# A four-layer kernel on one core: the scan's opening turns as pairs in two PSUM banks, z projected in its own turns, and attention's norm and first projections in one block

**Profiler page.** How to read it: one execution, slowest core, us unless ns; L and a number is a source line. 1 busy time by engine, 2 the same in 40 slices (tenths; PEclk the granted TensorE clock), 3 DMA queues, 4 the chain that set the end, 5 groups by cost and what they waited for, 6 DMA issues and landing times. The chain is left out here.

```text
span 2246.8 us, 28903 instructions
## 1 busy us (share of the span) xinstructions
PE 1921.2 (86%) x7500; PEld 817.6 (36%) x7500; DVE 1685.8 (75%) x2483; ACT 1242.4 (55%) x2578; POOL 988.4 (44%) x775
## 2 busy tenths in 40 slices
PE   5699999999999749938788888888898888888895
PEld 2244444344444225513233333332333333333342
DVE  5578678567766136666699989998999979999542
ACT  3165565655665623236677756665766665555353
POOL 1000000000000001121599989998899978777321
PEclk9699999999999869969899999999999999898998
DMA  5453353351450163012400040001300241110400
GB/s 155 71 91 69 61 91 64 67 90 40 74 88 15 24 186 83 1 61 89 174 29 29 28 174 29 28 28 60 139 28 28 85 183 43 38 34 29 126 24 19
DMA packets 105450, 155.72 MB, mean 69 GB/s; under 512 B 15118, under 2 KB 69134, under 8 KB 101087
## 3 DMA queue, kind: packets, MB, share of 16 engines
q1 hardware_dynamic: 105311, 154.08, 26.0%
HBM read 119.47 MB, written 34.08 MB: 68 GB/s over the span
## 5 line engine op out<-in xcount | busy, mean ns | idle before, releaser
L1719 POOL TENSOR_TENSOR hc<-hs,work 128x512 f32<-128x512 f32 x512 | 672.8, 1333 | 130.5 <-DVE hs L1908 118.1
L1385 PE MATMUL ps<-hc,identity 128*128 128x512 f32 x1024 | 547.6, 639 | 106.9 <-POOL hc L1719 100.4
L520 ACT ACTIVATE probs<-ps 128x512 f32<-128x512 f32 (+1 forms) x608 | 316.1, 577 | 241.3 <-PE ps L430 147.2
L1632 ACT ACTIVATE ps<-dts,na 128x512 f32<-128x512 f32 x512 | 346.1, 683 | 175.6 <-DVE hs L1908 173.3
L1385 PEld LDWEIGHTS ps<-hc,identity 128*128 128x128 f32 x1024 | 185.6, 197 | 430.9 <-POOL hc L1719 281.7
L1908 DVE TENSOR_TENSOR_SCAN hs<-ps,state,dbx 128x512 f32<-128x512 f32 x256 | 317.4, 1268 | 14.3 <-ACT ps L1632 11.8
L1908 DVE TENSOR_TENSOR_SCAN hs<-ps,dbx 128x512 f32<-128x512 f32 x256 | 304.3, 1209 | 13.5 <-ACT state L1586 5.6
L636 POOL TENSOR_TENSOR t_sin<-q_swap,cos_sin 128x512 f32<-128x512 f32 x32 | 41.6, 1301 | 613.0 <-DVE q_swap L557 613.0
L594 DVE TENSOR_REDUCE mx<-ps 128x1 f32<-128x512 f32 (+3 forms) x432 | 271.1, 665 | 34.7 <-PE ps L394 19.2
L394 PE MATMUL ps<-k,q 96*128 96x512 bf16 (+3 forms) x768 | 229.3, 340 | 18.1 <-DMA q<-split_parts 9.9
L1882 DVE TENSOR_TENSOR dbx<-ps,work 128x1024 f32<-128x1024 f32 x192 | 230.5, 1201 | 12.0 <-ACT ps L1515 12.0
(11 more groups left out here) (198 smaller groups left out, 2500.3 us busy)
## 6 DMA issues: line engine op xcount, KB each, us to landing
work<-bc_d SPq DMA_DIRECT2D x32, 1024.0 KB, 10.9
split_parts<-parts SPq DMA_DIRECT2D x32, 384.0 KB, 4.9
k<-split_parts SPq DMA_DIRECT2D x96, 128.0 KB, 4.5
q<-split_parts SPq DMA_DIRECT2D x96, 128.0 KB, 4.4
wxr<-in_w_in SPq DMA_DIRECT2D x32, 256.0 KB, 2.7
wzr<-in_w_in SPq DMA_DIRECT2D x32, 256.0 KB, 2.6
y_d<-yo SPq DMA_DIRECT2D x32, 256.0 KB, 2.1
w<-in_w_qkv SPq DMA_DIRECT2D x8, 768.0 KB, 4.5
```

The source lines that it names most:

```text
L520: act.activation(probs[:, j % 2, h:h + heads, hi - w:hi], st_ps[u % SLOTS][:, 0:heads * w].rearrange("p (x n) -> p x n", x=heads), ACT.Exp ...
L1385: pe.matmul(ps[:, PY, :], keep.ident[:], hc[:, n % HC_RING, :], start=False, stop=(n == NS - 1)).then_inc(s.ys, 1)
L1632: act.activation(ps[:, PDA + DA_SLOT[n], :], dts[:, par, :], ACT.Exp, scale=col(na, m, n)).then_inc(s.da, 1)
L1719: pool.tensor_tensor(hc[:, n % HC_RING, :], hs[:, n % RING, :], bcb[:, NS + n, :], ALU.mult).then_inc(s.hc, 1)
```

**Old kernel.**

| what | value |
|---|---|
| time, median of 3 runs | 2252.03 us (2250.55 to 2252.27) |
| the profiled execution: its own time | 2248.62 us |
| the profiled execution: span of the profile | 2246.8 us |
| granted TensorE clock, mean | 0.943 |
| TensorE busy | 1921.2 us (86%) |
| VectorE busy | 1685.8 us (75%) |
| ScalarE busy | 1242.4 us (55%) |
| GpSimd busy | 988.4 us (44%) |
| DMA queue q1 | 154.08 MB, 26.0% of 16 engines' time |

**Task.**

```python
x = x + _layernorm(attention(_layernorm(x), wq, wk, wv, wo))        # x: (2, 1024, 512) float32
x = x + _layernorm(clustered_dense(_layernorm(x), ...))
x = x + _layernorm(selective_scan_layer(_layernorm(x), ...))
x = x + _layernorm(mixture_of_low_rank_experts(_layernorm(x), ...))

def attention(x, wq, wk, wv, wo):            # 32 heads of 16, causal, rotary q and k
    q, k, v = rotary(x @ wq), rotary(x @ wk), x @ wv
    return softmax(causal(q @ k.T / 4)) @ v @ wo

def selective_scan_layer(h, ...):            # 1024 channels, 16 states a channel
    xs, z = split(h @ in_proj_w)
    xc = silu(conv4(xs) + conv_b)
    dt_r, B, C = rmsnorms(xc @ x_proj_w.T)
    dt = softplus(dt_r @ dt_proj_w.T + dt_bias)
    for t: state = exp(dt[t] * A) * state + dt[t] * B[t] * xc[t];  ys[t] = sum(state * C[t])
    return ((ys + D * xc) * silu(z)) @ out_proj_w.T
```

**Change tried.** Attention: the norm's own block is dissolved into the next one. Block 0's and 1's tokens (the first sequence) are normalised and turned first; the tiles of the second sequence are normalised within the first projections and turned behind them in two banks. The weights of group 0 are loaded behind the first two pieces of x. The order of the projected units becomes k and q of half 0, then k and q of half 1, in every group. Scan: the opening handles tiles in pairs, the even one in bank PX and the odd one in bank PZ, in four phases each, one phase a token tile; it projects x alone. z of a tile is projected in the tile's own scan turn, in the last block too (bank PX there, from state 9 on, with a silu in the next turn at state 2 and the gate at state 3). `sz` shrinks to one tile; the third token buffer, the base bias and the odd y buffer get tiles of their own, and the tail's weights come in two parts.

```diff
-PROJECT = "PPPPab" + "PPPPdaebfgh" * 3 + "PPPPdvefgh" + "twPPPPvtw"
+PROJECT = "PPPPabL" + "PPPPdaebfghL" + "PPPPdaebfghN" + "PPPPdaebfghN" + "PPPPdvefgh" + "twPPPPvXtwX"
...
-        with nc.Block() as block:
...
-                for g, s in enumerate((n.x0, n.x1, n.x2, n.x3)):
-                    sp.dma_start(xt[:, TB * g:TB * g + TB, :], x[g].rearrange("(t p) d -> p t d", p=P)).then_inc(s, 16)
...
-        units = ((1, 0), (1, 1), (0, 0), (0, 1))
+        units = ((1, 0), (0, 0), (1, 1), (0, 1))
...
-                for r in range(2):
-                    sp.dma_start(w3[:, r, :, :, :], w_qkv[r]).then_inc(w_in[r], 16)
+                sp.dma_start(ident_f[:], ident).then_inc(c.ident, 16)
+                load_x(0)
+                load_x(1)
+                sp.dma_start(w3[:, 0, :, :, :], w_qkv[0]).then_inc(w_in[0], 16)
+                sp.dma_start(cos_sin[:], rope).then_inc(c.rope, 16)
+                sp.wait_ge(c.ones, 1)
+                sp.dma_start(k6[QK:QK + 3, :, :], ones3.unsqueeze(1).broadcast_to([3, 2 * GH, S])).then_inc(c.ones_in, 16)
+                load_x(2)
+                load_x(3)
+                sp.dma_start(mask_f[:], masks).then_inc(c.mask, 16)
+                sp.dma_start(w3[:, 1, :, :, :], w_qkv[1]).then_inc(w_in[1], 16)
...
+                pe.wait_ge(c.ident, 16)
+                for t in range(ST):
+                    turn_tokens(t, t % 4, max(0, t - 3))
+                walk(PROJECT, {"P": first_chunk, "t": turn_values(0), "X": turn_late})
...
+                spread(0)
+                spread(1)
+                normalise(0)
+                normalise(1)
+                dve.wait_ge(c.rope, 16)
+                steps = rope_and_split(0)
+                steps.update(L=lambda n: spread(n + 2), N=lambda n: normalise(n + 2))
+                walk(PROJECT, steps)
...
-        def start(x2_tile, turn):
-
-            m = 0
-            for i in range(T2 + X2_LAG):
+        def start(x2_tile, step):
+
+            for i in range(TB + X2_LAG + 2 * MT + 1):
                 x2_tile(i)
-                if i >= TB + X2_LAG - 1 and (i - TB - X2_LAG + 1) % 2 == 0:
-                    turn(-1, m, m % 2)
-                    m += 1
-            for m in range(m, MT):
-                turn(-1, m, m % 2)
+                j = i - TB - X2_LAG + 1
+                if j >= 0:
+                    step(*divmod(j, 4))
...
             @block.tensor
...
+                def early(p, phase):
+                    if p < MT // 2 and phase < 2:
+                        for c in range(KC):
+                            project_x(-1, 2 * p + phase, phase, c, x_bank(phase))
+                    if p and phase == 1:
+                        for m in (2 * p - 2, 2 * p - 1):
+                            count_x(-1, m, m % 2)
...
             @block.scalar
...
+                def early(p, phase):
+                    if p < MT // 2 and phase in (1, 2):
+                        take_x(-1, 2 * p + phase - 1, phase - 1, x_bank(phase - 1))
...
+                    if p and phase == 0:
+                        for i in range(2):
+                            silu_x(-1, 2 * p - 2 + i, i)
+                        act.preload_act_table_set("natural_log_exp_and_others")
...
             @block.vector
...
+                def early(p, phase):
+                    if p < MT // 2 and phase == 0:
+                        head(-1, 2 * p, 0)
+                        head(-1, 2 * p + 1, 1)
+                    if p < MT // 2 and phase >= 2:
+                        for i in range(TAPS):
+                            tap(-1, 2 * p + phase - 2, phase - 2, i)
...
+Z_LATE = 9
...
-            return k >= 0, k < NB - 1, (k >= 0 if first else k < NB - 1), first, last
+            return k >= 0, k < NB - 1, k >= 0, first, last
...
                 def project_z(k, m, par, c):
...
-                        if from_on(T + MT - 1, 1):
-                            pe.wait_ge(s.zs, T + MT - 1)
-                    mm = pe.matmul(ps[:, PZ, :], wzr[:, 1 - par, c, :], xnT[:, c, j * BLK:(j + 1) * BLK],
+                        if from_on(T, 1):
+                            pe.wait_ge(s.zs, T)
+                        if k == LAST:
+                            pe.wait_ge(s.dts, min(T + 2, NB * MT))
+                            pe.wait_ge(o.ev, m)
+                    mm = pe.matmul(ps[:, bank, :], wzr[:, par, c, :], xnT[:, c, k * BLK:(k + 1) * BLK],
                                    start=(c == 0), stop=(c == KC - 1))
...
-                        c = n - (NS - KC if last else KC - 1)
+                        c = n - (Z_LATE if k == LAST else KC - 1)
                         if pz and 0 <= c < KC:
                             project_z(k, m, par, c)
...
                     for n in range(NS):
-                        if first and scans and n == 4:
-                            silu_z(T - 1, MT - 2)
+                        if k == LAST and m and n == 2:
+                            silu_z(k, T - 1)
                             act.preload_act_table_set("natural_log_exp_and_others")
...
-                        if scans and n == 2 and from_on(T, 1):
-                            gate(T - 1, MT - 1 if first else m - 1, 1 - par)
+                        if scans and n == (3 if k == LAST else 2) and from_on(T, 1):
+                            gate(T - 1, 1 - par)
...
                 for k in range(NB):
                     turns(act, k, turn)
+                silu_z(LAST, NB * MT - 1)
+                act.preload_act_table_set("natural_log_exp_and_others")
                 norm_second(WITH_SCAN - 1)
```

More of the change, by code:

```diff
@@ L118, in from_on, with late_bank @@
     return not isinstance(count, int) or count >= n
+def late_bank(t):
+    return t % 2
 def max_width(i, p):
@@ L182, in attention_stage @@
         scratch = nc.dram_tensor("split_parts", (2, 3, GH, HD, S), BF16, kind="Internal").ap()
-        c = semaphores(nc, ctx, "ac", "ident const cast ones ones_in")
-        n = semaphores(nc, ctx, "an", "x0 x1 x2 x3 stats aggr lnv rstd xn tr ev")
+        c = semaphores(nc, ctx, "ac", "ident rope mask cast ones ones_in vones")
+        norm = semaphores(nc, ctx, "an", "x0 x1 x2 x3 stats aggr lnv rstd xn tr ev")
         a = semaphores(nc, ctx, "aa", "w0 w1 proj took swap sin rot hi rest mid lo kept0 kept1 rep00 rep01 rep10 rep11 vproj vt vtr vdone "
@@ L256, in attention_stage @@
-        units = ((1, 0), (1, 1), (0, 0), (0, 1))
+        units = ((1, 0), (0, 0), (1, 1), (0, 1))
         NU = len(units)
+        x_in = (norm.x0, norm.x1, norm.x2, norm.x3)
         kept, rep, w_in = (a.kept0, a.kept1), ((a.rep00, a.rep01), (a.rep10, a.rep11)), (a.w0, a.w1)
@@ L298, in send @@
                         sp.dma_start(scratch[w, :, :, :, tb * BLK:tb * BLK + BLK].rearrange("s h r t -> (h r) s t"),
-                                     parts[:, tb, :, :]).then_inc(kept[tb], 16)
+                                     parts[:, u % 2, :, :]).then_inc(kept[u % 2], 16)
                         if last_too or u < NU - 1:
@@ L454, in first_chunk, with turn_tokens, turn_late @@
                 def first_chunk(n):
+                    if n < NU * KC and n % KC == 0:
+                        pe.wait_ge(norm.ev, TB * (units[n // KC][1] + 1))
                     project(0, 0, 0, n < NU * KC)(n if n < NU * KC else n - NU * KC)
-                walk(PROJECT, {"P": first_chunk, "t": turn_values(0)})
+                def turn_tokens(t, bank, read):
+                    pe.wait_ge(norm.xn, t + 1)
+                    if read:
+                        pe.wait_ge(norm.ev, read)
+                    for k in range(KC):
+                        mm = pe.transpose(ps[:, bank, k * P:k * P + P], xt[:, t, k * P:k * P + P], ident_f[:])
+                    mm.then_inc(norm.tr, 1)
+                def turn_late(n):
+                    for t in range(ST + TB * n, ST + TB * n + TB):
+                        turn_tokens(t, late_bank(t), t - 3 if t < ST + 2 else t - 1)
+                pe.wait_ge(c.ident, 16)
+                for t in range(ST):
+                    turn_tokens(t, t % 4, max(0, t - 3))
+                walk(PROJECT, {"P": first_chunk, "t": turn_values(0), "X": turn_late})
+                pe.wait_ge(c.cast, 2)
                 for n in range(NMAX - 1):
@@ L460, in _ @@
                 max_turn(0)
+                pe.wait_ge(norm.ev, B * ST)
+                pe.wait_ge(c.ones_in, 16)
                 turn_groups(pe, quad)
@@ L479, in part1 @@
                         if from_on(before, 1):
-                            act.wait_ge(kept[units[u][1]], before * 16)
-                        act.activation(parts[:, units[u][1], 0, :], q_rot[:], ACT.Copy).then_inc(a.hi, 1)
+                            act.wait_ge(kept[u % 2], before * 16)
+                        act.activation(parts[:, u % 2, 0, :], q_rot[:], ACT.Copy).then_inc(a.hi, 1)
                     def part2(u):
                         act.wait_ge(a.rest, Gn * NU + u + 1)
```

(185 more changed lines are left out.)

144 lines of the change are left out of this document (49 added, 95 removed).

**Estimate beforehand.** Stages in series were taken to set the end, with VectorE becoming the limit in the scan's opening. The terms 12 + 25 + 1 - 7 = 31 us gained gave 2221 us, with 2206 to 2238 us in 8 of 10.

**After the run.**

| | before | after |
|---|---|---|
| time, median | 2251.29 us (2246.49 to 2252.27, 4 runs) | 2215.34 us (2212.68 to 2217.96, 4 runs) |
| span of the profiled execution | 2246.8 us | 2212.4 us |
| granted TensorE clock, mean | 0.943 | 0.946 |

A forecast was written before the change was run, and what follows sets the result against it.

The forecast's parts named there:

- 12 from attention's opening: Start of attention: early weights let block 0 be projected near 18.5 us instead of 30.93, gaining 12 us.
- 25 from the scan's: Scan's opening, 965 to 1091 us: z leaves and paired tiles overlap hand-overs, so 126 us becomes 101, 25 gained.
- 1 from merged silus: Block borders of the scan: merging silus there returns 1 us.
- 5 in the last block: Last block's eight turns: added z matmuls, silu and table loads charged at 0.6 us a turn, 5 in all.
- 2 at the last gate: Last gate, after the last block's turns: a charge of 2 us.
- the closing chain of 15 us: End of the scan's opening, last silu (1076.44) to first decay (1091.53): 15 us that stays.
- 14 us of hand-overs: Scan's opening: some 14 us of hand-overs between engines remain within the forecast 101 us.
- VectorE becomes the limit: Scan's opening: with pairs overlapping the hand-overs, VectorE, at 72.07 us of work, sets the pace.
- 29 us of z leave TensorE: Scan's opening: eight projections of z, 3.60 us each, 29 in all, leave TensorE's 82.49 us of work.
- norm work between the units: Attention's opening: norm work put between the projected units takes about 1 us off the gain.
- a decay may be held back: Last block: ScalarE's added silu with two table loads, with 16 us free, may delay a decay.
- placing of z in TensorE's idle time: Last block: z's 3.60 us fall late in each turn, where TensorE's idle 4.7 of 36.90 us lies.

**Why the prediction was right, and where it was not.**

The forecast was 2221 us, 31 us faster, as 12 from attention's opening, 25 from the scan's, 1 from merged silus, less 5 in the last block and 2 at the last gate. Measured: 2215.34 us, 36 us faster.

**Main cause.** About three quarters of the gain is the scan's opening, which went from 126.2 to 99.6 us because the hand-overs of two tiles overlap. Before, each tile went through projection, read-out, taps and silu one after the other, and VectorE waited eight times for a projection to be read out, 37.3 us in all; in the changed kernel its waits in that stretch sum to 11.5 us. With the opening one tile at a time again, and everything else changed, the opening took 134.0 us and the kernel 2246.94 us, no different from before (ratio 0.9991, 0.9982 to 1.0001), though the gain in attention was still in it. With pairs kept but a single bank the opening took 113.9 us, so that the second bank is worth 14.3 us, a small part of it by the clock.

**The opening's size: right, in part by luck.** The forecast took VectorE's 72 us, the closing chain of 15 us and 14 us of hand-overs, 101 us; the trace shows 73, 15.1 and some 11.5 in the stretch of the pairs, 99.6 (about 2 us of VectorE's work lie inside the closing chain and are counted twice in this sum; some 2 us of small gaps are not in it). The 14 us were worked out from no row, so that they came close is luck. That VectorE becomes the limit does not show: in the pairs' stretch it works 45.3 of 59.0 us and TensorE 46.4. One remark did no work: that 29 us of z leave TensorE (in the trace seven of the eight projections of z lay in the opening, 25 us). z lay beside taps and silu. With single tiles and no z the opening took 134.0 us, longer than with it; with matmuls of the same size put back, read by nobody, 124.0 us.

**Attention: right.** The forecast had the first projection 12.4 us earlier, less 1 us for norm work between the units, and called it 12. The first projection came 11.2 us earlier (30.93 to 19.76) and itself took 3.60 us instead of 5.12; the first store came 12.0 us earlier (44.72 to 32.73) and the first exp 11.7 us. With attention alone put back the scan stage began 13.3 us later and took as long as in the changed kernel (1258.4 us against 1259.3). The order of the units, put back alone, left the kernel at 2215.97 us.

**The last block: the sum right by luck, the cause wrong.** The forecast charged 5 us there, because TensorE and ScalarE have z to do in each turn, and a decay may be held back. The stretch grew by 6.1 us. But the loss was not z's work; it was the gate (VectorE's product of the scan's sums and silu of z), moved from state 2 to state 3 of the turn's 16, which the forecast did not price. TensorE, which works in order, waited 21.7 us for it over the block (longest 4.5), ran part of what followed at the lower clock, and handed on the expert logits late, for which VectorE waited 12.5 us. With the gate back at state 2 and z, silu and table loads kept, the stretch took 308.9 us instead of 322.4, less than the 316.3 of before, and the kernel 2195.59 us (ratio to before 0.9766, 0.9749 to 0.9782). The forecast's placing of z in TensorE's idle time does hold: in that run VectorE waits 1.7 us in the whole block.

**Two small terms were not borne out.** Silus merged at block borders were to give 1 us; the turns up to the last block took 0.9 us more, while in the other runs, with the same turns, they took 688.9 to 693.3 us against 689.7, so that nothing of this size can be told. The last gate was to cost 2 us for its silu and table loads; the tail became 1.0 us shorter. VectorE waits for TensorE's last sums at that gate anyway (5.31 us before, 4.20 after), and the silu of z, done at 2065.0 us, was ready before the gate's start at 2070.1.

**What to carry to other kernels.**

Where tiles pass through several engines one by one, look at the waits and not only at the work. Here VectorE's 37.3 us of waits for hand-overs were what a second tile in flight, with a bank of its own, could remove, while taking z off TensorE, which had more work than VectorE (82.49 against 72.07 us), gained nothing. When a step is moved later in an in-order engine's list, price what other engines do behind it: here a gate one state later cost 13.5 us over the last block, and the 3.6 us of matmuls added to each of its turns cost nothing that shows.

**What the runs showed of the hardware.**

Less work on TensorE made the chain longer. With single tiles, leaving z out took the granted clock of the opening to 0.70; four of the eight projections took 4.2 to 4.6 us, and the two passes behind each silu, which came after a wait of 4.50 us, 2.07 us at a granted clock of 0.50 (1.2 GHz, the lower of the two levels). With matmuls of no use in z's place it was 0.83, and from the third tile on they took 3.60 and 1.12 us at a granted clock of 1.00 (2.4 GHz, the upper level): 134.0 us against 124.0. The changed kernel's opening pays this too: its granted clock is 0.72, and its third and fifth projections take 4.97 and 6.03 us; whether idle matmuls would gain there was not run.

The last block shows the same direction, though more than z changed in it: 0.91 before, 0.97 with z in its turns, 0.99 with z and the gate at state 2. Two turns of after show what it costs there (TensorE's timeline): behind the same wait of 2.50 us two passes take 1.12 us in one turn and 2.08 in the next, which starts at the lower level:

```profile
1924.96 1.12 PE L1478 MATMUL ps<-xc,skip 128*128 128x512 f32 x2 [2.50 <-DVE yo L1891]
...
1961.47 2.08 PE L1478 MATMUL ps<-xc,skip 128*128 128x512 f32 x2 [2.50 <-DVE yo L1891]
```

In the second of these turns VectorE waited 2.55 us for the logits, in the first 0.86.

The Trainium skill, "TensorE: Matmul & The Clock Gate", Part 1, says that the slow clock is the default and that activity releases it. The runs agree as to activity: 0.70 without the idle matmuls, 0.83 with them.
